# Attention with a tree-shaped feed-forward layer on eight cores: weights asked for beside the first x tiles, layer norms moved up, leaf masks derived on VectorE, last tile in column halves

## What was changed

The loads of Wk and Wv no longer wait for the first x tile, the first x tiles are issued from two queues, and three small constants are loaded after the x tiles 4 to 6. The layer norms of tiles 4 and 5 are emitted ahead of the value copies of the first four tiles, and the transpose of tile 4 between them. In the loop over tiles the layer norm of tile t+2 and the maximum of the keys come ahead of the value projection, and the Wo products lie elsewhere. The path matmul is made for the inner nodes alone: VectorE turns its result into a mask of 0 and 1, multiplies it by the decision (right children), subtracts (left children), and multiplies the activations by the whole mask; the host orders the columns so that the last inner level lies in rows 0 to 63. The last tile is finished in two column halves.

```diff
 def load_first(t):
-    d = Y.dma_start(out=f_x[t], in_=x_d[128 * t:128 * (t + 1), :])
+    q = "Y" if t % 2 == 0 else "S"
+    d = em.eng[q].dma_start(out=f_x[t], in_=x_d[128 * t:128 * (t + 1), :])
...
-    for dst, src in ((s_path, path_d), (s_thr, thr_d), (s_bcol, bcol_d)):
-        ev_c = load_c(dst, src)
-
     ev_wk, ev_wv = [], []
-    em.wait("G", x_at[0][2])
...
     for s in range(NF, NF + 3):
         load_x(s)
+    for dst, src in ((s_path, path_d), (s_thr, thr_d), (s_bcol, bcol_d)):
+        ev_c = load_c(dst, src)
...
     def c_mm(p, ev_dec):
-        wait_slot(3)
-        em.wait("T", ev_dec)
-        for ab in range(2):
-            i = T.matmul(pp[3][:, 512 * ab:512 * (ab + 1)], s_path[:, 128 * ab:128 * (ab + 1)],
-                         s_dec[p % 2], start=True, stop=True)
+        em.wait("T", bank_free[6], ev_dec)
+        i = T.matmul(pp[3][:, 0:512], s_path, s_dec[p % 2], start=True, stop=True)
...
     def c_mask(p, ev, ev_silu):
-        em.wait("V", ev, ev_silu)
-        for ab in range(2):
-            m = s_msk[:, 1024 * p + 512 * ab:1024 * p + 512 * (ab + 1)]
-            e = em.sig(V.scalar_tensor_tensor(m, pp[3][:, 512 * ab:512 * (ab + 1)],
-                                              s_thr[:, ab:ab + 1], m,
-                                              ALU.is_ge, ALU.mult), "sv")
-        free_slot(3, e)
+        dec = s_dec[p % 2]
+        em.wait("V", ev, on_free[0])
+        e = em.sig(V.tensor_scalar(s_on[:, 0:512], pp[3][:, 0:512], s_thr[:, 0:1], None,
+                                   ALU.is_ge), "sv")
+        bank_free[6] = e
+        em.wait("V", e)
+        e = em.sig(V.tensor_tensor(s_on[0:64, 512:1024], s_on[0:64, 0:512], dec[0:64, :],
+                                   ALU.mult), "sv")
+        em.wait("V", e)
+        e = em.sig(V.tensor_tensor(s_on[64:128, 512:1024], s_on[0:64, 0:512],
+                                   s_on[0:64, 512:1024], ALU.subtract), "sv")
+        em.wait("V", e, ev_silu)
+        m = s_msk[:, 1024 * p:1024 * (p + 1)]
+        e = em.sig(V.tensor_tensor(m, m, s_on, ALU.mult), "sv")
+        on_free[0] = e
         return e
...
+    def o_last(i_, t, s, mask_ev):
+        x, xi, ev_x = x_at[NT + t]
+        for half in range(2):
+            c = slice(512 * half, 512 * (half + 1))
+            o_attn(i_, s, (half,))
+            e = o_ffn(i_, s, mask_ev, (half,))
+            em.wait("V", e, ev_x)
+            e = em.sig(V.tensor_tensor(x[:, c], pp[s][:, c], x[:, c], ALU.add), "sv")
+            em.wait("Y", e)
+            em.sig(Y.dma_start(out=y_d[128 * t:128 * (t + 1), c], in_=x[:, c]), f"so{xi}", 16)
...
-    for t in range(NF):
-        stage_vcopy(t, t, proj(t, t, s_wv, ev_wv, hi))
     for t in (NF, NF + 1):
         ln_stats(t)
         ln_apply(t)
-    transpose_xn(NF, 4)
+    em.wait("V", ev_c)
+    ev_bq1 = em.sig(V.tensor_scalar(s_bq1, s_bcol[:, 0:8], 1.0, None, ALU.add), "sv")
+    for t in range(NF):
+        stage_vcopy(t, t, proj(t, t, s_wv, ev_wv, hi))
+        if t == 1:
+            transpose_xn(NF, 0)
...
+        if t + 1 < NT:
+            transpose_xn(t + 1, 4)
+        ev_e = phik_add(t, 0, ev_k)
         r = t - TPB - 4
         if 0 <= r < 8:
             m_half(0, r, 0, 5, ev_bdt)
-        if t + 1 < NT:
-            transpose_xn(t + 1, 4)
+        if t + 2 < NT:
+            ln_stats(t + 2)
+        phik_max(t, ev_e)
+        if t + 2 < NT:
+            ln_apply(t + 2)
         ev_v = proj(t, 1, s_wv, ev_wv, range(8))
+        stage_vcopy(t, 1, ev_v)
         if 0 <= r < 8:
             m_half(0, r, 1, 5, ev_bdt)
-        phik_max(t, phik_add(t, 0, ev_k))
-        stage_vcopy(t, 1, ev_v)
-        if t + 2 < NT:
-            ln_stats(t + 2)
-            ln_apply(t + 2)
...
                     n_mul(3, ev3)
+                    if first_g:
+                        ev_kb[1] = kb_ops(1, ev_kvs, ev_zero)
+                        em.wait("V", rn_free[1])
+                        ev_bd = bd_ops(1)
+                        on_free[0] = ev_bd
...
-                if first_g and p == 1:
-                    ev_kb[1] = kb_ops(1, ev_kvs, ev_zero)
-                if first_g and p == 2:
-                    ev_bd = bd_ops(1)
```

More of the change, by code:

```diff
@@ L28, with _chunk_col @@
 SET_SILU = "silu_and_others"
+def _chunk_col(node):
+    if node >= NINT:
+        up, right = (node - 1) // 2, node % 2 == 0
+        return 1, up - 63 + (0 if right else 64)
+    return 0, node - 63 if node >= 63 else 64 + node
 def _path_tables():
[L32 to L35, removed]
+    path = np.zeros((128, 128), dtype=np.float32)
+    thr = np.full((128, 1), -0.5, dtype=np.float32)
+    for node in range(NINT):
+        col = _chunk_col(node)[1]
         n = node
@@ L40, in _path_tables @@
             right = n == 2 * up + 2
-            path[up, ab, col] = 1.0 if right else -1.0
+            path[_chunk_col(up)[1], col] = 1.0 if right else -1.0
             rights += int(right)
             n = up
-        thr[col, ab] = rights - 0.5
-    return path.reshape(128, 256), thr
+        thr[col, 0] = rights - 0.5
+    return path, thr
 class Em:
@@ L117, in build_nc @@
     s_ident = sb("s_ident", 128, BF16)
-    s_path = sb("s_path", 256, BF16)
+    s_path = sb("s_path", 128, BF16)
     s_kb = [sb(f"s_kb{b}", 1024, BF16) for b in range(NB)]
     s_bv = sb("s_bv", 512, F32)
-    s_thr = sb("s_thr", 2, F32)
+    s_thr = sb("s_thr", 1, F32)
     s_bcol = sb("s_bcol", 24, F32)
@@ L150, in build_nc @@
     s_dec = [s_xn[1][:, 0:512], s_xn[1][:, 512:1024]]
+    s_on = s_bv.bitcast(BF16)
     s_rn = [s_msk[:, 2048:4096].bitcast(F32), s_msk[:, 4096:6144].bitcast(F32)]
@@ L539, in c_mm, with o_attn @@
         return e
+    on_free = [None]
     def c_mask(p, ev, ev_silu):
-        em.wait("V", ev, ev_silu)
-        for ab in range(2):
-            m = s_msk[:, 1024 * p + 512 * ab:1024 * p + 512 * (ab + 1)]
-            e = em.sig(V.scalar_tensor_tensor(m, pp[3][:, 512 * ab:512 * (ab + 1)],
-                                              s_thr[:, ab:ab + 1], m,
-                                              ALU.is_ge, ALU.mult), "sv")
-        free_slot(3, e)
+        dec = s_dec[p % 2]
[13 more added lines that the diff above has]
+        on_free[0] = e
         return e
-    def o_attn(i_, s):
+    def o_attn(i_, s, halves=(0, 1)):
         wait_slot(s)
@@ L554, in o_attn @@
             em.wait("T", qn_ev[j], m_ev[j])
-            for half in range(2):
+            for half in halves:
                 i = T.matmul(pp[s][:, 512 * half:512 * (half + 1)],
@@ L560, in o_attn, with o_ffn @@
         return em.sig(i, "st")
-    def o_ffn(i_, s, mask_ev):
+    def o_ffn(i_, s, mask_ev, halves=(0, 1)):
         em.wait("T", ev_wout)
@@ L590, in build_nc @@
     ev_bk1 = em.sig(V.tensor_scalar(s_bk1, s_bk1, 1.0, None, ALU.add), "sv")
-    em.wait("V", ev_c)
-    ev_bq1 = em.sig(V.tensor_scalar(s_bq1, s_bcol[:, 0:8], 1.0, None, ALU.add), "sv")
     lo, hi = range(0, 4), range(4, 8)
@@ L710, in build_nc @@
                 s = take()
+                if t == NT - 1:
+                    o_last(i_, t, s, mask_ev)
+                    continue
                 ev_attn = o_attn(i_, s)
@@ L730, in _prepare @@
     bcol[:, 0:8] = f["L0_attn_bq"].reshape(8, 128).T
[L731 to L738, removed]
+    for node in range(NNODES):
+        ab, col = _chunk_col(node)
+        rows = np.arange(PAR) * NNODES + node
+        wint[:, :, 128 * ab + col] = win[rows].T
+        woutt[:, 128 * ab + col] = wout[:, rows].T
+        bcol[col, 8 + ab:24:2] = bin_[rows]
     woutt[0, 127] = f["L0_attn_bo"]
```

## What the kernel has to compute

```python
# x: 16 x 2048 x 1024; 16 heads of 64
xn = (x - mean(x)) / sqrt(var(x) + 1e-5)
q, k, v = xn @ Wq.T + bq, xn @ Wk.T + bk, xn @ Wv.T + bv
q, k = where(q > 0, q + 1, exp(q)), where(k > 0, k + 1, exp(k))
kv    = einsum('bhnd,bhnm->bhdm', k, v)               # per sequence and head
norm  = maximum(einsum('bhnd,bhd->bhn', q, k.sum(2)), 1e-6)
attn  = (einsum('bhnd,bhdm->bhnm', q, kv) / norm) @ Wo.T + bo
# feed-forward layer: 8 trees of 255 nodes, depth 7
logits = xn @ W_in.T + b_in
act    = silu(logits)
on     = nodes on the path from the root: right where logit > 0, else left
ffn    = (act * on) @ W_out.T
y = x + attn + ffn
```

## The kernel as it stood

| | |
|---|---|
| time, median of 3 | 1026.17 us |
| the profiled execution, its own time | 1025.25 us |
| its span (slowest core; all cores 1020.7 to 1024.0) | 1024.0 us |
| TensorE (PE) busy | 975.1 us, 95%, 5104 matmuls |
| VectorE (DVE) busy | 435.4 us, 43% |
| ScalarE (ACT) busy | 345.5 us, 34% |
| chain that ended last, share of TensorE | 91% |
| TensorE busy from 185 to 283 us | 79.45 of 98 us |
| DMA engines busy from 32 to 38 us | 1.03 of their time |
| last matmul's addition (L576), start | 1019.96 us |

### Its profile

How to read it: one execution, slowest core, us unless ns; L and a number is a source line. 1 busy time by engine, 2 the same in 40 slices (tenths; PEclk the granted TensorE clock), 3 DMA queues, 4 the chain that set the end, 5 groups by cost and what they waited for, 6 DMA issues and landing times.

```text
span 1024.0 us, 13108 instructions; the slowest of 8 cores (1020.7 to 1024.0 us)
## 1 busy us (share of the span) xinstructions
PE 975.1 (95%) x5104; PEld 448.0 (44%) x5104; DVE 435.4 (43%) x600; ACT 345.5 (34%) x466; POOL 18.2 (2%) x29
## 2 busy tenths in 40 slices
PE   2979999888799999999999999999999999999998
PEld 0434444433344444444444444444444444444443
DVE  3435656633456613630651462164136316504621
ACT  1334445434446402620630351075025106303510
POOL 3010000000001000000000000000000000000000
PEclk9989999999999999999999999999999999999999
DMA  9739932121118222002102201440220121022011
GB/s 189 154 77 196 206 99 82 43 63 42 42 63 119 46 72 94 0 25 100 41 1 83 83 1 42 111 95 1 83 83 1 36 88 42 1 83 83 1 42 62
DMA packets 23291, 70.94 MB, mean 69 GB/s; under 512 B 2368, under 2 KB 2496, under 8 KB 23232
## 3 DMA queue, kind: packets, MB, share of 16 engines
q1 hardware_dynamic: 14560, 51.20, 15.0%
q0 software_dynamic: 8528, 18.88, 11.7%
q10 hardware_dynamic: 144, 0.03, 0.0%
HBM read 72.20 MB, written 16.78 MB: 87 GB/s over the span
## 4 chain that ended last, share of the span: by engine, by line
PE 91%; DVE 2%; issue 2%; DMA 2%; ACT 2%; POOL 0%; DVEq 0%; ACTq 0%; POOLq 0%
PE p L567 22%; PE p L503 21%; PE p L310 20%; PE p L453 11%; PE p L556 11%; PE p L535 3%; PE p L281 2%; DMA s_kvw<-wkt 1%; PE p L473 1%; ACT s_phi L327 1%; PE p L358 1%; DVE s_xn L266 1%; DVE s_st L249 1%; DMA s_wq<-x 1%; DVE s_st L250 1%
## 5 line engine op out<-in xcount | busy, mean ns | idle before, releaser
L310 PE MATMUL p<-s_kvw,s_xnt 128*128 128x512 bf16 x1024 | 237.0, 389 | 9.5 <-DMA s_kvw<-wkt 6.3
L503 PE MATMUL p<-s_xnt,s_win 128*128 128x512 bf16 x1024 | 231.4, 379 | 0.4 <-ACT s_wo L428 0.4
L567 PE MATMUL p<-s_kvw,s_msk 128*128 128x512 bf16 x1024 | 226.2, 379 | 0.0
L310 PEld LDWEIGHTS p<-s_kvw,s_xnt 128*128 128x128 bf16 x1024 | 100.4, 100 | 131.1 <-issue 22.8
L458 ACT ACTIVATE s_phi<-p,s_bcol 128x512 bf16<-128x512 f32 x64 | 43.7, 683 | 326.7 <-PE p L453 326.7
L503 PEld LDWEIGHTS p<-s_xnt,s_win 128*128 128x128 bf16 x1024 | 100.1, 98 | 121.4 <-issue 0.8
L567 PEld LDWEIGHTS p<-s_kvw,s_msk 128*128 128x128 bf16 x1024 | 100.2, 98 | 120.8
L576 DVE TENSOR_TENSOR s_x<-p,s_x 128x1024 f32<-128x1024 f32 x32 | 39.2, 1225 | 263.2 <-PE p L567 263.2
L545 DVE SCALAR_TENSOR_TENSOR s_msk<-p,s_thr,s_msk 128x512 bf16<-128x512 f32 x128 | 90.2, 746 | 89.8 <-PE p L535 81.5
L556 PE MATMUL p<-s_wo,s_phi 128*128 128x512 bf16 x512 | 115.7, 379 | 0.0
L453 PE MATMUL p<-s_xnt,s_wq 128*128 128x512 bf16 x512 | 114.6, 379 | 0.0
(11 more groups left out here) (70 smaller groups left out, 443.2 us busy)
## 6 DMA issues: line engine op xcount, KB each, us to landing
s_x<-x SPq DMA_DIRECT2D x60, 512.0 KB, 3.6
y<-s_x SPq DMA_DIRECT2D x32, 512.0 KB, 2.7
s_wo<-wot POOLq DMA_DIRECT2D x2, 2048.0 KB, 20.4
s_win<-wint POOLq DMA_DIRECT2D x1, 4096.0 KB, 64.0
s_kvw<-woutt POOLq DMA_DIRECT2D x1, 4096.0 KB, 30.3
s_wq<-x SPq DMA_DIRECT2D x4, 512.0 KB, 7.8
s_kvw<-wkt POOLq DMA_DIRECT2D x8, 256.0 KB, 14.8
s_kvw<-wvt POOLq DMA_DIRECT2D x8, 256.0 KB, 25.6
```

Source lines behind the costliest of these rows:

```text
L310: i = T.matmul(pp[s][:, 512 * half:512 * (half + 1)], s_xnt[g][:, 512 * c + 128 * q:512 * c + 128 * (q + 1)], s_w[:, 1024 * c + 512 * half ...
L503: i = T.matmul(pp[s][:, 512 * ab:512 * (ab + 1)], s_win[:, 2048 * c + c0:2048 * c + c0 + 128], s_xnt[G_][:, 512 * c:512 * (c + 1)], start= ...
L567: i = T.matmul(pp[s][:, 512 * half:512 * (half + 1)], s_msk[:, 512 * n + 128 * i_:512 * n + 128 * (i_ + 1)], s_wout[:, 1024 * n + 512 * ha ...
```

## Timing with the edit

The kernel now needs 4.3% less time.

The changed kernel takes 981.88 us (median) against 1025.69 us for the kernel before in the same comparison; the ratio is 0.9567, 95% interval 0.9549 to 0.9586. The profiled execution took 980.99 us with a span of 979.6 us, where that of before had 1024.0 us.

What follows compares the result with a forecast made beforehand. The prediction took TensorE, 95% busy, to bound the kernel. Its gains of 13.8 + 21.5 + 8 + 3 + 1 = 47 us gave about 979 us, with a range of 970 to 993 us.

Steps and rivals of the forecast that it cites:

- The term: Key/value loop, 185 to 283 us: norm ahead of the value projection removes the 17.6 us wait and slow matmuls; 21.5 us.
- Path matmuls: Leaf masks: one of two path matmuls per tree is left; 8 groups times 8 trees times 0.216 us, 13.8 us.
- The way to slower: Leaf masks: VectorE's four mask operations at one element per cycle, 4.4 us a tree against TensorE's 3.7; costs 45 us; chance 0.03.
- layer norms waiting for x: Addition to the slower case: if layer norms also came to wait for x, the time would be about 1029 us.
- The fifth tile: TensorE's gap from 54.12 to 59.86 us: norm and transpose move ahead of it, slow matmuls after it go; 8 us.
- The start: First weights, waited for during 14.42 us: asking earlier mostly reorders transfers, as DMA engines are full from 2 us; 3 us.
- The tail: Last tile, finished by halves: 1 us.
- matmuls that run slow after each gap: Key/value loop, 185 to 283 us: matmuls slow after each layer norm wait should go; 4 us, within the 21.5 us.

## Looking back

### Why the prediction was right, and where its reasons failed

**The main cause.** The change made the kernel 4.3% faster, 44 us, and 23.1 us of them come from the order of the loop over tiles, beside the eight tiles that also carry a Wo product. With that loop alone put back into the changed kernel the time rose to 1005.4 us and TensorE waited 17.6 us for the layer norm again, 8 times. The term had been put at 21.5 us.

**Its reason was only half right, and the near hit of this term is in part luck.** The prediction had the layer norm wait because it stands behind work of the tile before, and credited the norm's move ahead of the value projection with the whole term. The wait is real, but the norm was the last link and not the cause. The cause is ScalarE's list: the copy of the second Wo product, which TensorE runs behind the value projection, stood in front of the exponential of the keys, whose input had been ready 3.9 us earlier in the tile that was followed, and key maximum, statistics and norm followed in turn. With nothing moved but the products (the second one behind the value copy) the kernel before took 1002.2 us; with nothing moved but the key map (addition, exponential and maximum, ahead of the value projection), 1002.45 us. Either gives some 23 us, the whole term, without moving a norm. With nothing moved but the norms it took 1015.8 us, some 10 us less than before: the wait for the norm went, as forecast, but the norm then stood in front of the addition that frees the PSUM slot in which the next key projection accumulates, and TensorE waited there 26 times, 9.6 us in all. The changed kernel emits the key addition ahead of the norm and shows no such wait. The step that failed is that the norm's move is what closes the gap: by itself it gives less than half of the gain, and the gain comes without it. The term came out because the same change also moved the products and the key map, on which the prediction had not counted.

**Path matmuls, put at 13.8 us, gave 12.2 us.** Six of the eight groups gained their 8 x 0.216 = 1.73 us in full. The first gained 0.32 us: the work on the second sequence's kv sums (0.87, 0.69 and 1.40 us on VectorE) now stands ahead of a decision, and a path matmul waits 1.23 us for VectorE there. The fifth gained 1.51 us; there a product with Wo for the second sequence waits 1.2 us for ScalarE, 0.9 us before. With a second, unused path matmul added back the time was 13.8 us longer and a group took its old 88.06 us.

**The way to slower did not open.** The prediction gave it a chance of 0.03: VectorE's mask operations would take one element per cycle and a tree cost it 4.4 us. They took 0.42 us for 64 x 512 and 0.69 us for 128 x 1024, all in bf16 in SBUF. On fp32 operands in SBUF the same instruction, tensor_tensor, took 0.69 us for half the columns, 128 x 512 (line L406 of the changed kernel). The Trainium skill, in "VectorE: DVE Perf Modes", section "The perf-mode tier table", has tensor_tensor at 2x for bf16 in SBUF and 1x for fp32; the trace agrees, with twice the columns in the same 0.69 us. With 0.75 us each for decision and threshold a tree is 3.03 us of VectorE; in its dense stretches trees follow each other in 3.23 us, under TensorE's 3.67 us. The room is about 0.4 us a tree. By estimate one more operation of the 0.42 us kind, which start 0.52 us apart, would bring VectorE to 3.75 us and make it the limit; no run shows it. The prediction's price of going slower, 1029 us, lies 5 us above its own 979 + 45 us; for these 5 us, layer norms waiting for x, it gave no working.

**The fifth tile, put at 8 us, gave 7.0 us.** Its layer norm and transpose were moved ahead of TensorE's gap in front of its projections. The 5.74 us gap and the slow matmuls behind it (6.23 us for 16 instead of 3.48 us) went, but the transpose now waits 0.97 us: it writes to a PSUM bank that the first value copy frees, and that copy stands on ScalarE behind the two small functions (0.29 and 0.20 us) of the sixth tile's layer norm.

**The start, put at 3 us, gave no shown gain.** The prediction said that the DMA engines are full and that asking earlier mostly reorders the transfers, and still counted 3 us. On the slowest core the projections behind the fourth transpose begin 0.8 us earlier, but within one execution the cores differ there by over 4 us, and the median of the eight moved by less than 0.1 us (27.96 to 27.90 us). With the weights gated on the first x tile again the time was 980.6 us, the same. What came first for one side came later for the other: the chain before waits 14.42 us for a weight chunk, after it 16.0 us for an x tile. The layer norms of the first tiles did come to wait longer for x, 10.2 us instead of 5.6 us in all on the slowest core, but the projections behind them began no later. The second queue for x did not bring x sooner: with the weights gated again and x still on two queues, the statistics of the second tile begin at 8.55 to 10.35 us over the eight cores, against 6.99 to 8.93 us before the change. The Trainium skill, in "DMA: Bandwidth & Descriptors", section "Rules for kernel authors", says that spreading transfers over issuing engines does not help bandwidth since all use the same 16 DMA engines; the run agrees in so far as the second tile did not come in sooner.

**The tail, put at 1 us, gave 1.3 us**: with the last tile in two column halves the last addition takes 0.69 us instead of 1.22 us, and its store lands in 2.0 us instead of 2.8 us.

Three terms were too high by 4.8 us together (path matmuls 1.6, fifth tile 1.0, start 2.2) and two too low by 1.9 us (loop 1.6, tail 0.3), so 979 us was forecast and 981.88 us measured.

### What to carry to other kernels

When an engine waits for the last link of a chain, follow the idle time back link by link, on every engine's list, until an instruction is found that was ready but stood behind one that wasn't: that place in the list is the cause, and here one cut there did as much as the reordered loop. Before an operation is moved up, ask what it will stand in front of; if it waits for another engine, what frees PSUM must go ahead of it. Where the transfers already fill the time of the DMA engines, as in the kernel before (busy for 0.8 to 1.2 of their time from 2 to 44 us), expect of an earlier request only that something else waits. And before a small gain at the start is believed, compare all cores: here they differ by 4 us in one execution.

### What was not expected of the hardware

The prediction counted 4 us for matmuls that run slow after each gap beside the Wo products. They came after some gaps only. The granted clock in the kernel before, there (busy times of PE, PEld, DVE, ACT, POOL with instructions, granted clock as a share of 2.4 GHz, DMA share, GB/s):

```profile
203.00:207.00 4.00, 2.28 (x13) 1.22 (x14) 1.95 (x2) 1.98 (x4) 0.00 (x0) 0.77 0.33 76
...
228.00:232.00 4.00, 4.00 (x23) 1.86 (x21) 0.56 (x1) 1.07 (x2) 0.00 (x0) 1.00 0.41 131
...
240.00:244.00 4.00, 4.00 (x14) 1.56 (x13) 0.00 (x0) 0.00 (x0) 0.00 (x0) 0.67 0.23 90
```

The value projections behind two of the eight gaps, and one behind a third, in the chain that ended last:

```profile
205.39 5.07 PE p L310 x16
...
228.18 3.45 PE p L310 x16
...
238.76 5.14 PE p L310 x16
```

TensorE waited up to 2.5 us in every tile there. Behind two of the eight waits its clock fell to the lower of its two levels (1.2 instead of 2.4 GHz) for a part of the time, and 16 matmuls took 5.07 and 5.14 us instead of 3.45 us; behind the other six, much alike, the 16 took 3.45 us. So the gaps cost more than their length: from 185 to 283 us TensorE was idle for 18.55 us, and of the 4.6 us that are left of the 23.1 us these two projections are 3.3 us. What tells the two gaps from the six is open. After the change the granted clock is 1.00 on all eight cores, before it was 0.991 to 0.993.
